# The tail of a transformer layer's kernel in a fixed order per engine, with ScalarE making half of the high parts

**Trace summary.** How to read it: one execution, slowest core, us unless ns; L and a number is a source line. 1 busy time by engine, 2 the same in 40 slices (tenths; PEclk the granted TensorE clock), 3 DMA queues, 4 the chain that set the end, 5 groups by cost and what they waited for, 6 DMA issues and landing times.

```text
span 253.8 us, 6168 instructions; the slowest of 8 cores (249.7 to 253.8 us)
## 1 busy us (share of the span) xinstructions
PE 230.3 (91%) x2414; PEld 120.9 (48%) x2414; DVE 192.4 (76%) x362; ACT 147.5 (58%) x253; POOL 171.8 (68%) x172
## 2 busy tenths in 40 slices
PE   8387876999999999999999999999999997889793
PEld 2121323555565655555554556565555674434230
DVE  3368694689888887888887898879799457669695
ACT  2543553667686757666575756676565765248330
POOL 1604157496987878796969978786777982475472
PEclk9777999899999999999999999999999999999999
DMA  6322464634352534433232415242332000000011
GB/s 113 97 62 62 103 178 144 155 90 85 84 106 75 115 77 100 97 86 82 45 79 51 99 30 114 45 92 54 75 83 46 3 0 4 0 3 0 0 41 41
DMA packets 19195, 17.88 MB, mean 70 GB/s; under 512 B 3424, under 2 KB 17376, under 8 KB 19168
## 3 DMA queue, kind: packets, MB, share of 16 engines
q1 hardware_dynamic: 18880, 17.48, 30.2%
q10 hardware_dynamic: 288, 0.02, 0.1%
HBM read 4.35 MB, written 0.52 MB: 19 GB/s over the span
## 4 chain that ended last, share of the span: by engine, by line
PE 66%; DVE 13%; SPq 9%; issue 3%; DMA 3%; ACT 3%; POOL 1%; DVEq 0%; ACTq 0%
PE ps_s L908 9%; PE ps_s L902 9%; SPq L218 8%; PE ps_z L777 6%; PE ps_o L801 5%; PE ps_o L802 5%; PE ps_o L803 5%; PE ps_m L737 5%; PE ps_m L741 3%; PE ps_m L738 3%; PE ps_m L809 3%; DVE a L685 3%; DMA y_tok<-y 2%; DVE mx L538 1%; DMA stack<-mrow 1%
## 5 line engine op out<-in xcount | busy, mean ns | idle before, releaser
L301 POOL TENSOR_TENSOR p_lo<-p 128x512 bf16<-128x512 f32 x126 | 128.9, 1041 | 42.0 <-ACT p L393 41.7
L393 ACT ACTIVATE p<-ps_s 128x512 f32<-128x512 f32 x128 | 76.2, 596 | 40.9 <-PE ps_s L908 38.6
L528 DVE TENSOR_REDUCE mx<-ps_z 128x2 f32<-128x1024 f32 x60 | 73.4, 1223 | 21.3 <-PE ps_z L777 21.0
L801 PE MATMUL ps_o<-vt,p 128*128 128x65 bf16 x512 | 60.4, 194 | 0.2 <-DVE o_sb L554 0.2
L802 PE MATMUL ps_o<-vt,p 128*128 128x64 bf16 x512 | 60.4, 195 | 0.0
L803 PE MATMUL ps_o<-vt,p_lo 128*128 128x65 bf16 x512 | 60.0, 193 | 0.0
L801 PEld LDWEIGHTS ps_o<-vt,p 128*128 128x128 bf16 x512 | 48.7, 98 | 14.6 <-issue 1.6
L802 PEld LDWEIGHTS ps_o<-vt,p 128*128 128x128 bf16 x512 | 48.3, 98 | 12.7 <-issue 0.6
L908 PE MATMUL ps_s<-stack 65*128 65x512 bf16 x128 | 49.0, 383 | 2.9 <-DMA stack<-mrow 2.9
L902 PE MATMUL ps_s<-stack 128*128 128x512 bf16 x128 | 48.9, 382 | 0.0
L803 PEld LDWEIGHTS ps_o<-vt,p_lo 128*128 128x128 bf16 x512 | 48.3, 100 | 0.0
(11 more groups left out here) (153 smaller groups left out, 356.4 us busy)
## 6 DMA issues: line engine op xcount, KB each, us to landing
stack<-h_stage SPq DMA_DIRECT2D x32, 128.0 KB, 2.4
stack<-l_stage SPq DMA_DIRECT2D x64, 64.0 KB, 2.0
stack<-h_stage SPq DMA_DIRECT2D x64, 64.0 KB, 2.0
w<-w SPq DMA_DIRECT2D x12, 256.0 KB, 3.0
y_tok<-y SPq DMA_DIRECT2D x2, 256.0 KB, 4.3
x1T<-yT SPq DMA_DIRECT2D x1, 512.0 KB, 3.7
outT<-o_st SPq DMA_DIRECT2D x4, 128.0 KB, 1.8
stack<-mrow SPq DMA_DIRECT2D x15, 2.0 KB
```

Source lines behind the costliest of these rows:

```text
L301: nc.gpsimd.tensor_tensor(p_lo[:, h, kc, :], p32[:, h, kc, :], p_hi(h, kc), ALU.subtract).then_inc(S["plo_ok"], 1)
L393: act.activation(p32[:, h, kc, :], ps_s[:, s % 2, :], ACT.Exp, scale=SCALE).then_inc(S["exp_ok"], 1)
L528: nc.vector.tensor_reduce(mx[:, x % 2, :, t], ps_z[:, :, :], AX.X, ALU.max).then_inc(S["max_ok"], 1)
L801: mm(d, ph, vh, start=(kc == 0 and t == 0), stop=False, skip_group_check=True)
```

**Old kernel.**

| what | value |
|---|---|
| median of 3 runs | 255.33 us |
| the profiled execution, its time | 255.91 us |
| its span, slowest core (core 4) | 253.8 us (all cores 249.7 to 253.8) |
| PE, DVE, ACT, POOL busy | 91%, 76%, 58%, 68% |
| PE share of the chain that ended last | 66% (DVE 13%) |
| 126 low parts of p on POOL | 128.9 us, 1041 ns each |
| 18 GELUs on ACT (L425) | 10.6 us, idle before them 15.3 us |
| 16 gate products on DVE (L685) | 10.9 us, idle before them 4.5 us |

**Computes.**

```python
def layer(x):                       # x: 16 x 512 x 128, float32
    x = x + attention(layernorm(x)) # 16 heads of 64, biases on q, k, v and the output
    return x + ffn(layernorm(x))

def ffn(x):                         # 2 shared and 16 routed experts, 64 wide
    shared = einsum('tse,she->th', gelu(einsum('th,seh->tse', x, shared_up)), shared_down)
    probs = softmax(x @ router_w.T)
    topk_p, topk_i = top_k(probs, 4)
    gate = zeros_like(probs).at[rows, topk_i].add(topk_p)
    act = gelu(einsum('th,reh->tre', x, routed_up)) * gate[:, :, None]
    return shared + einsum('tre,rhe->th', act, routed_down)
```

**Patch.** The loop over the tail's chunks is written out on each engine.
- TensorE: `up(0)` and `up(1)` stand inside the last pair (places 8 and 14, into banks of ps_z and ps_m), `up(2)` inside the last PV product; the other ups, spreads, downs and turns are listed one by one, with `up(9)` right behind `up(8)` and `up(11)`, `up(12)` ahead of the last gates' first spread.
- The rings of `a_hi`, `a_lo`, `a32` have four buffers; GELU outputs from chunk 10 on go into `p32`, which PV no longer needs.
- ScalarE casts the high parts of chunks 10 to 17 (`gated_hi`); VectorE keeps those of 0 to 9.
- VectorE makes the low parts of chunks 12, 15 and 17, before only of 17; GpSimd makes the others, and takes the power for the layer norm ahead of low part 3, before behind it.
- VectorE's order is written out: chunk 0's cast stands ahead of the last normalisation, chunk 1 ahead of `o_lo`, chunk 2 ahead of `add_wo`.

```diff
+PE_UP_FIRST = {8: 0, 14: 1}
+RING = 4
+DVE_A_LO = (12, 15, 17)
...
+        def up_bank(k):
+            return ps_z[:, 1, :] if k == 0 else ps_m[:, 1, :] if k == 1 else ps_s[:, k % 2, :]
+
+        def gelu_out(k):
+            return gl[:, k % 3, :] if k <= CH else p32[:, (k - CH - 1) // NB, (k - CH - 1) % NB, :]
...
-            for k in range(K_ALL - 1):
-                pool.wait_ge(S["ah_ok"], k + 1)
-                nc.gpsimd.tensor_tensor(a_lo[:, k % 3, :], (gl if k % CH == 0 else a32)[:, k % 3, :], a_hi[:, k % 3, :],
-                                        ALU.subtract).then_inc(S["al_ok"], 1)
-                if k == TAIL_POOL["rstd"]:
+            for k in range(K_ALL):
+                if k == 3:
                     rstd_of(3)
+                if k not in DVE_A_LO:
+                    pool.wait_ge(*high_ready(k))
+                    nc.gpsimd.tensor_tensor(a_lo[:, k % RING, :], gelu_out(k) if k % CH == 0 else a32[:, k % RING, :],
+                                            a_hi[:, k % RING, :], ALU.subtract).then_inc(S["al_ok"], 1)
...
+            def gated_hi(k):
+                act.wait_ge(S["act_ok"], gated(k))
+                act.activation(a_hi[:, k % RING, :], a32[:, k % RING, :], ACT.Copy).then_inc(S["ah_act"], 1)
+
+            gelu(0)
+            gelu(1)
+            gelu(2)
+            o_hi(X - 1)
+            gelu(3)
...
+            gelu(12)
+            gated_hi(10)
+            gelu(13)
+            gated_hi(11)
...
+            gelu(17)
+            gated_hi(15)
+            gated_hi(16)
+            gated_hi(17)
...
+            for part in range(2):
                 normalise(2 * LAST, part)
             add_wo(LAST - 1)
+            chunk_hi(0)
             for part in range(2):
                 normalise(2 * LAST + 1, part)
+            activate(1)
+            o_lo(LAST)
+            activate(2)
+            add_wo(LAST)
+            activate(3)
+            dve.wait_ge(S["x1_turned"], 2)
+            for part in range(3):
+                ln_stats(3, turned, part)
+            activate(4)
+            ln_shift(3)
+            activate(5)
+            ln_lo(3)
+            activate(6)
+            route_diff(1)
+            activate(7)
+            for part in range(5):
+                route_gates(1, part)
+            activate(8)
+            chunk_hi(9)
+            gate_lo(1)
+            gate_chunk(10)
+            gate_chunk(11)
+            result(0)
+            gate_chunk(12)
+            chunk_lo(12)
+            gate_chunk(13)
+            gate_chunk(14)
+            gate_chunk(15)
+            chunk_lo(15)
+            gate_chunk(16)
+            gate_chunk(17)
+            chunk_lo(17)
             result(1)
...
+                    if x == X - 1 and at in PE_UP_FIRST:
+                        if PE_UP_FIRST[at] == 1:
+                            pe.wait_ge(S["gTl_ok"], 1)
+                        up(PE_UP_FIRST[at])
...
             for kc in range(NB):
                 pe.wait_ge(*p_lo_ready(2 * LAST + 1, kc))
                 pv_chunk(2 * LAST + 1, kc)
-            up(0)
+                if kc == 2:
+                    up(2)
+            pe.wait_ge(S["o_ok"], 2 * LAST + 1)
+            spread_gates(1)
             pe.wait_ge(S["o_ok"], 2 * LAST + 2)
             pe.wait_ge(S["acc_ok"], LAST)
             turn_o()
-            up(1)
+            spread_gates(2)
+            up(3)
+            down(0)
             out_proj(LAST)
+            down(1)
+            up(4)
+            turn_x1(1)
...
+            up(8)
+            up(9)
+            spread_gates(7)
+            down(6)
+            up(10)
+            spread_gates(8)
+            down(7)
+            turn_gates(1)
+            up(11)
+            down(8)
+            up(12)
+            down(9)
+            pe.wait_ge(S["gTl_ok"], 2)
+            spread_gates(10)
+            spread_gates(11)
+            up(13)
+            down(10)
+            spread_gates(12)
+            up(14)
+            down(11)
...
+            spread_gates(17)
+            down(16)
+            down(17)
```

More of the change, by code:

```diff
@@ L45 @@
 DVE_FIRST_V = {2: 1, 4: 2, 6: 3}
-TAIL_PE = dict(turn=3, turn_ln=7, route=8)
-TAIL_DVE = dict(acc=1, stats=3, norm=5, ln_lo=6, diff=7, gates=8, gate_lo=9, result=12)
-TAIL_ACT = dict(o_hi=0, ln=5, ln_hi=6, rexp=8, gate_hi=9)
+PE_UP_FIRST = {8: 0, 14: 1}
+RING = 4
 POOL_W_LO = 4
 DVE_P_LO = (5, 7)
-TAIL_POOL = dict(rstd=3)
+DVE_A_LO = (12, 15, 17)
 def weight_chunks(pairs, up_chunks):
@@ L147, in preln_layer @@
         warm = sb("warm", [P, N], BF16)
-        a_hi = sb("a_hi", [P, 3, N], BF16)
-        a_lo = sb("a_lo", [P, 3, N], BF16)
+        a_hi = sb("a_hi", [P, RING, N], BF16)
+        a_lo = sb("a_lo", [P, RING, N], BF16)
         gl = sb("gl", [P, 3, N], F32)
-        a32 = sb("a32", [P, 3, N], F32)
+        a32 = sb("a32", [P, RING, N], F32)
         o_st = sb("o_st", [P, B, N], F32)
@@ L163, in preln_layer @@
             x1_turned x1_ok logits diff_ok rexp_ok gate_chain gates_ok
-            gT gTh_ok gTl_ok up gelu gbc act_ok ah_ok al_ok last_lo down out_ok stored""".split()
+            gT gTh_ok gTl_ok up gelu gbc act_ok ah_ok ah_act al_ok al_dve down out_ok stored""".split()
         S = {n: sem(n) for n in names}
@@ L185, in v_bank, with high_ready, low_ready, gated @@
             return (ps_m[:, 0, :], ps_m[:, 1, :], ps_o[:, 0, :], ps_o[:, 1, :])[kc] if g == 0 else ps_m[:, 1, :]
+        def up_bank(k):
+            return ps_z[:, 1, :] if k == 0 else ps_m[:, 1, :] if k == 1 else ps_s[:, k % 2, :]
+        def gelu_out(k):
+            return gl[:, k % 3, :] if k <= CH else p32[:, (k - CH - 1) // NB, (k - CH - 1) % NB, :]
+        def high_ready(k):
+            return (S["ah_ok"], k + 1) if k <= CH else (S["ah_act"], k - CH)
+        def low_ready(k):
+            if k in DVE_A_LO:
+                return S["al_dve"], DVE_A_LO.index(k) + 1
+            return S["al_ok"], k + 1 - sum(i < k for i in DVE_A_LO)
+        def gated(k):
+            return k // CH * RC + k % CH
         def max_steps(x):
@@ L422, in gelu @@
                 act.wait_ge(S["up"], k + 1)
[L423 to L438, removed]
+                if k == 3:
+                    act.wait_ge(*low_ready(0))
+                elif 3 < k <= CH:
+                    act.wait_ge(S["act_ok"], gated(k - 3))
+                elif k == CH + 1:
+                    act.wait_ge(S["pv"], 2 * X)
+                act.activation(gelu_out(k), up_bank(k), ACT.Gelu).then_inc(S["gelu"], 1)
+            def gated_hi(k):
[6 more added lines that the diff above has]
+            gelu(3)
+            gelu(4)
+            gelu(5)
+            ln_norm(3, ps_m[:, 1, :].rearrange("p (t d) -> p t d", d=D))
+            gelu(6)
+            xT_hi(3)
+            gelu(7)
+            route_exp(1)
+            gelu(8)
+            gelu(9)
+            gelu(10)
+            gate_hi(1)
+            gelu(11)
+            gelu(12)
+            gated_hi(10)
+            gelu(13)
+            gated_hi(11)
+            gelu(14)
+            gated_hi(12)
+            gelu(15)
+            gated_hi(13)
+            gelu(16)
+            gated_hi(14)
+            gelu(17)
+            gated_hi(15)
+            gated_hi(16)
+            gated_hi(17)
         @block.vector
@@ L669, in _, with gate_chunk, chunk_hi, chunk_lo @@
             LAST = X - 1
-            for part in range(2):
-                normalise(2 * LAST, part)
-            add_wo(LAST - 1)
             turned = ps_m[:, 1, :].rearrange("p (t d) -> p t d", d=D)
-            def activate(k):
[L677 to L690, removed]
+            def gate_chunk(k):
+                i = gated(k)
+                dve.wait_ge(S["gelu"], k + 1)
+                dve.wait_ge(S["gbc"], i)
+                if k >= RING:
+                    dve.wait_ge(S["down"], k - RING + 1)
+                nc.vector.tensor_tensor(a32[:, k % RING, :], gelu_out(k), ps_o[:, (i - 1) % 2, :], ALU.mult).then_inc(S["act_ok"], 1)
+            def chunk_hi(k):
+                if k % CH == 0:
+                    dve.wait_ge(S["gelu"], k + 1)
+                    if k >= RING:
+                        dve.wait_ge(S["down"], k - RING + 1)
+                    src = gelu_out(k)
+                else:
+                    dve.wait_ge(S["act_ok"], gated(k))
+                    src = a32[:, k % RING, :]
+                nc.vector.tensor_copy(a_hi[:, k % RING, :], src).then_inc(S["ah_ok"], 1)
+            def chunk_lo(k):
+                dve.wait_ge(*high_ready(k))
+                nc.vector.tensor_tensor(a_lo[:, k % RING, :], a32[:, k % RING, :], a_hi[:, k % RING, :],
+                                        ALU.subtract).then_inc(S["al_dve"], 1)
+            def activate(k):
+                gate_chunk(k)
+                chunk_hi(k)
             def result(b):
@@ L698, in _ @@
             for part in range(2):
+                normalise(2 * LAST, part)
+            add_wo(LAST - 1)
+            chunk_hi(0)
+            for part in range(2):
```

(52 more changed lines are left out.)

**Forecast.** After the last attention pair VectorE was taken as the bound, with a serial chain through every engine and TensorE nearly as full; 255.3 - 3.5 (earlier last eight) - 0.6 (within them) = 251.2 us, range 248.8 to 253.8.

**Outcome.** New time over old: 1.0186, so slower.

The changed kernel takes 260.27 us (median of 4 runs, 259.15 to 260.86) beside 255.1 us before (4 runs). The ratio is 1.0186, 95% interval 1.0132 to 1.024: slower by 1.3 to 2.4%, outside the stated range, where faster was forecast. The profiled execution took 260.01 us, its slowest core (core 7) 258.2 us from first to last instruction.

A forecast was written before the change was run, and what follows sets the result against it.

The forecast's parts named there:

- The last eight gain 0.6 us: Last eight chunks: casts moved to ScalarE take 5.2 us from VectorE, 2 return, stalls eat nearly all, leaving 0.6 us.
- TensorE needs 47 matmuls, 10.2 us, against some 13.7 before: Last eight chunks: TensorE's matmul need after the change, 10.2 us, set against some 13.7 us before.
- The last eight chunks start 3.5 us earlier: Tail ahead of the last eight chunks: early broadcast and refilled waits bring their start 3.5 us forward.
- The first half of the step: Tail after the last pair: output projection's addition starts 1.8 us earlier, one chunk fewer (1.34 us) ahead of the shift.
- way to the other side: Tail: GpSimd and VectorE waits plus 1.3 us for up groups cancel gains, 256.5 us; within 1% had chance 0.16.
- the sum: Whole kernel: 255.3 us less 3.5 for the earlier last eight and 0.6 within them, 251.2 us.
- Two up groups inside the last pair fill gaps and cost nothing: Last attention pair: two matmul groups moved into it fill gaps there; nothing charged.

**Why the prediction was wrong.**

The prediction was 251.2 us, 4.1 faster; measured were 260.27 us, 1.9% slower. The main cause is the last eight chunks, between the gates of batch 1 and the end: they take 18.09 us where they took 14.43, 3.66 of the 4.8 us lost. Two parts of the change make this loss together. The gates' first spread comes late in TensorE's list, so the first gate product starts 3.01 us behind the low part of the last gates instead of 1.23. And the casts on ScalarE, with low parts 12 and 15 on VectorE, slow the chunks themselves: from the first product to the result copies it takes 15.08 us instead of 13.20. With the casts and the two low parts back where they were, 13.40 us follow the first product, and the stretch took 16.41 us; with the spreads moved forward in TensorE's list as well, the product starts at 1.73 us and the stretch took 14.92.

- *The last eight gain 0.6 us, since VectorE loses 5.2 us of casts and takes on 2, and stalls eat nearly all of the rest.* This is the step that failed most: the stalls were sized at 5.2 - 2 - 0.6 = 2.6 us. VectorE was the fullest engine there, and it was relieved, by 4.22 us of work in the stretch (13.08 us of 14.43 before, 8.86 of 18.09 after); but its idle time grew by 7.9 us. The time then went by the way of one chunk: spread, product on VectorE, cast on ScalarE, low part on GpSimd, down. Low parts 12 and 15 on VectorE stand ahead of the next gate product and wait 1.05 us each for ScalarE's cast. I had named these waits, but not added them up along the lists.
- *TensorE needs 47 matmuls, 10.2 us, against some 13.7 before.* The count was right, the comparison was not: 10.2 us is work, 13.7 us the time that passed before from the first spread to the end of the last matmul, waits included and for 53 matmuls. After, the 47 took 15.5 us (239.59 to 255.10). Nor was the wait for the first spread priced: up 11, down 8 (waiting for its low part until 238.06), up 12 and down 9 stand ahead of it, so the gates were ready at 237.73 us and spread at 239.59. With the casts on VectorE the earlier spreads gave 1.49 us.
- *The last eight chunks start 3.5 us earlier.* They started no earlier (22.8 us behind the last normalisation, 22.67 before), and 1.2 us later if the longer last pair is counted in. The first half of the step was right: the output projection's addition came 2.0 us earlier (1.8 forecast), the layer norm's shift 3.4 us, both counted from the last normalisation. What failed was the step from there to the gates. The power of the variance ahead of low part 3, which the prediction named only as a way to the other side, held GpSimd, so TensorE stood 2.99 us for low part 3, then for the turn, then, on all eight cores of the changed kernel, ran a chunk at a granted clock of about half, and the router's inputs waited behind that chunk. On a core where TensorE stood as long and the clock stayed full, in the kernel with the casts back, the stretch took 22.08 us; so the clock is about 0.7 us of it, the order 2.2. With the power behind low part 3 and the turn one chunk later the stretch took 19.90 us: 2.8 under the kernel before, and the kernel took 257.22 us instead of 260. Even so the last eight began only 1.7 us earlier than before, counted from the last row of maxima (14.06 + 19.90 against 13.02 + 22.67 us), half of what the sum had booked. The prediction also took the whole tail to be bound by VectorE and put about 18 us of TensorE's and 18.5 of VectorE's work ahead of the gates; in this stretch VectorE was busy for 15.93 of 22.67 us before, and in the 19.90 us the two were busy for 16.63 and 14.99.
- *Two up groups inside the last pair fill gaps and cost nothing.* The pair grew by 1.04 us: from the last row of maxima to the last normalisation it took 14.06 us, 13.02 before. TensorE is busy for 13.96 of those 14.06 us, 12.06 of 13.02 before; two of the exponentials wait 0.85 us for scores instead of 0.21, one behind each group of three matmuls. So most of their 1.3 us (six matmuls) was not filled into gaps. This is read from the two traces; the groups were not taken out alone.

  TensorE by stretch, the pair, core 7 after:
```profile
200.13:214.19 14.06, 13.96 (x212) 9.35 (x210) 7.32 (x17) 10.07 (x17) 9.74 (x11) 1.00 0.01 3
```
- The way to the other side that the prediction named, 256.5 us, had the right sign and three right parts (GpSimd's wait for the variance, VectorE's waits for the casts, 1.3 us for the up groups). It assumed that stalls would about cancel the gains, which ends within 1% of the kernel before; in the last eight the stalls were 3.66 us larger than the gain. A time so much slower had been given a chance of 0.04.

The Trainium skill, PSUM — Partial Sum Buffer, section Engine vs sequencer instructions, says that matmuls start and complete in program order, and that the other three engines' queues are strict FIFO; by that rule a wait in one list holds all behind it, and the traces agree: TensorE's 2.99 us for low part 3 held spread 5, whose gates had long been there, the gates ready at 237.73 us were spread at 239.59, and with ups two ahead of the casts' list the period of a chunk was 3.48 us.

The three mended places together gave 253.79 us, 0.7% faster than the kernel before (0.9903 to 0.9963), with the dearer pair still in. So early gates are worth time; the change as written spent more than that on the order around them. The 0.49 us by which the last eight are still longer than before (14.92 against 14.43) all lie ahead of the first product: down 8, which waits for its low part, stands ahead of the first spread. What stays open: whether the casts on ScalarE or the two low parts on VectorE did more, whether the power's place or the turn's place did more, and the up groups by themselves.

**What to carry to other kernels.**

Taking work off the fullest engine helps only while that engine stays the limit: write down the way of one item over all engines, with the distance in each engine's list between its producer and its consumer, and compare it with the pace. Lists of different engines are one design: a cast behind the GELU of two chunks later needs ups three ahead, and with two the chunk took 3.48 us instead of 1.52. Compare work with work and elapsed time with elapsed time. Cut the trace at the same instruction on every core; with stretches that repeat within 0.02 us, parts of a change can be priced one by one even where the whole time scatters by 2 us.

**What the runs showed of the hardware.**

TensorE's clock fell behind short stops, on most cores. After it had stood still 2.99 us and again 0.53 us in the changed kernel, core 7, the granted clock from 226 to 230 us was 0.57, a mix of its two levels, 2.4 and 1.2 GHz; matmuls took 0.63 us each at 0.43 us spacing, against 0.38 and 0.22 at the full clock. With those stops gone it was 1.00 in the same place on all eight cores. The same stops do not always bring the fall, nor at the same point: in the kernel with the casts back on VectorE one core stood 3.00 and 0.52 us and stayed at 1.00 (22.08 us from the last normalisation to the last gates), and the other seven fell and took 22.74 to 23.34. A fall near the end costs too: with the spreads earlier and the casts on ScalarE five cores ran the last 2 us ahead of the result copies at 0.51 to 0.70 and took 17.45 to 17.80 us for the last eight, three stayed at 1.00 and took 16.92 to 16.94.

VectorE's cast of a 128x512 tile took 0.43 us alone and twice that beside a low part on GpSimd. In the kernel with the casts back on VectorE, core 0, VectorE:
```profile
243.23 0.43 DVE L725 CAST a_hi<-a 128x512 bf16<-128x512 f32 x1
...
244.28 0.88 DVE L725 CAST a_hi<-a 128x512 bf16<-128x512 f32 x1
```
and GpSimd, whose low part ends at 244.89, where the second cast goes on to 245.16:
```profile
243.73 1.16 POOL L331 TENSOR_TENSOR a_lo<-a,a_hi 128x512 bf16<-128x512 f32 x1 [2.17 <-DVE a_hi L725]
```
The Trainium skill, SBUF — State Buffer, section Who interferes with whom, says that a VectorE cast in a two-port mode and a GpSimd instruction shut each other out of a shared pair of ports, the later one waiting. The trace agrees in that the cast ended 0.27 us behind GpSimd's end, and 0.28 us behind it in the kernel before too (core 4: the low part from 238.77 ends at 239.93, the cast from 239.32 at 240.21); that it did nothing until then is not shown. ScalarE's casts of the same tile took 0.62 to 0.63 us in the changed kernel, hardly less than VectorE's mean of 0.656 before: a chunk's cast got hardly shorter by the move, and its hand-overs became more.
